# First attention layer: a new order of transfers in the one DMA queue, with one semaphore per turned head

**Profile.** One profiled execution on the slowest core, in us unless ns is written; L12 is line 12 of the kernel. 1 busy time (PEld: TensorE's weight loads), 2 busy tenths in 40 slices (PEclk: granted clock), 3 DMA queues, 4 the chain that ended last, 5 costly groups with the idle time before them and its releaser, 6 DMA issues.

```text
span 4601.1 us, 139180 instructions
## 1 busy us (share of the span) xinstructions
PE 4232.2 (92%) x39172; PEld 3125.5 (68%) x39172; DVE 3924.6 (85%) x12527; ACT 3620.2 (79%) x11400; POOL 2478.6 (54%) x2207
## 2 busy tenths in 40 slices
PE   4557999999999999999999979999999999999999
PEld 0005666666666666666666668888888888888887
DVE  7777888888888888888888868888888888888888
ACT  3436888888888888888888858888888888888887
POOL 3006777777777777777777633333333333333333
PEclk7778999999999999999999989999999999999999
DMA  9885666666666666666666634444444444444443
GB/s 333 324 310 169 205 208 206 210 207 212 205 211 205 211 208 205 211 205 212 204 208 209 201 88 105 106 105 106 107 105 106 106 107 104 106 106 108 103 106 93
DMA packets 780178, 787.33 MB, mean 171 GB/s; under 512 B 108272, under 2 KB 607344, under 8 KB 780144
## 3 DMA queue, kind: packets, MB, share of 16 engines
q1 hardware_dynamic: 780144, 786.93, 55.5%
HBM read 443.75 MB, written 208.67 MB: 142 GB/s over the span
## 4 chain that ended last, share of the span: by engine, by line
PE 50%; DVE 12%; DMA 12%; issue 10%; SPq 8%; POOL 4%; ACT 2%; DVEq 1%; ACTq 0%; POOLq 0%
PE ps L756 11%; PE ps L658 9%; DMA pT_sb<-turned_dram 8%; PE ps L674 5%; PE ps L619 5%; DVE prod L1064 5%; PE ps L804 4%; PE ps L648 4%; PE ps L792 4%; DVE ps L1046 3%; SPq L330 2%; PE ps L608 2%; ACT p_sb L855 2%; PE ps L733 2%; POOL og_sb L474 1%
## 5 line engine op out<-in xcount | busy, mean ns | idle before, releaser
L1046 DVE CUSTOM_DVE_ANT_0 ps<-ps,nbias 128x256 f32<-128x256 f32 x4096 | 1640.4, 448 | 395.6 <-PE ps L619 219.0
L844 ACT ACTIVATE p_sb<-ps,nmax 128x256 f32<-128x256 f32 x2048 | 960.7, 481 | 246.2 <-DVE nmax L1046 238.5
L855 ACT ACTIVATE p_sb<-ps,nmax 128x256 f32<-128x256 f32 x2048 | 946.3, 471 | 175.9 <-DVE nmax L1046 175.9
L1064 DVE STREAM_TRANSPOSE prod<-p_sb 128x256 f32<-128x256 f32 x1024 | 603.9, 630 | 18.1 <-ACT p_sb L855 1.1
L658 PE MATMUL ps<-ident_sb,p_sb 128*128 128x128 f32 x4096 | 615.0, 273 | 0.0
L474 POOL TENSOR_TENSOR og_sb<-gr_sb,prod 128x512 f32<-128x512 f32 x256 | 325.6, 1272 | 514.1 <-DMA prod<-sums_dram 493.9
L1046 DVE DVE_READ_ACCUMULATOR2_ANT nmax<- 128x1 f32 x4096 | 582.8, 142 | 0.0
L648 PE MATMUL ps<-pT_sb,v_sb 128*64 128x256 f32 x4096 | 500.1, 386 | 61.9 <-DMA pT_sb<-turned_dram 60.1
L1106 DVE SCALAR_TENSOR_TENSOR qk_sb<-ps,qk_sb 128x512 f16<-128x512 f32 x768 | 530.9, 691 | 15.4 <-ACT qk_sb L887 9.8
L524 POOL TENSOR_TENSOR ya<-ya,mean_r 128x512 f32<-128x512 f32 x128 | 164.3, 1283 | 648.6 <-DMA ya<-x_dram 642.9
L658 PEld LDWEIGHTS ps<-ident_sb,p_sb 128*128 128x128 f32 x4096 | 479.6, 141 | 12.3 <-ACT p_sb L844 0.4
(11 more groups left out here) (144 smaller groups left out, 9303.3 us busy)
## 6 DMA issues: line engine op xcount, KB each, us to landing
turned_dram<-prod SPq DMA_DIRECT2D x512, 256.0 KB, 2.1
pT_sb<-turned_dram SPq DMA_DIRECT2D x512, 256.0 KB, 3.8
stacked<-qk_sb SPq DMA_DIRECT2D x2048, 64.0 KB, 2.0
prod<-sums_dram SPq DMA_DIRECT2D x512, 128.0 KB, 3.0
x_in<-in_x_dram SPq DMA_DIRECT2D x128, 256.0 KB, 3.0
w_in<-in_ln_w_dram SPq DMA_DIRECT2D x128, 256.0 KB, 3.3
b_in<-in_ln_b_dram SPq DMA_DIRECT2D x128, 256.0 KB, 4.2
x_dram<-x SPq DMA_DIRECT2D x128, 256.0 KB, 2.1
```

The source lines that it names most:

```text
L844: nc.scalar.activation(p_sb[:, h % 4, t, :], psS[h % 2][:, t, :], ACT.Exp, bias=nmax[:, par, 2 * h + t:2 * h + t + 1], scale=-1.0, accum_o ...
L855: nc.scalar.activation(p_sb[:, h, t, :], psS0[h][:, t, :], ACT.Exp, bias=nmax[:, par, 2 * h + t:2 * h + t + 1], scale=-1.0, accum_out=rsum ...
L1046: last = v.tensor_tensor_reduce(bank[:, t, :], bank[:, t, :], nbias[:, h, t, :], 1.0, BIG, ALU.add, ALU.min, nmax[:, par, 2 * h + t:2 * h ...
L1064: last = v.transpose(blocks[:, h, :, t, :].rearrange("p (i u) j -> p i u j", u=JT), p_sb[:, h, t, :].rearrange("p (u j i) -> p i u j", u=J ...
```

**Timings so far.**

| what | value |
|---|---|
| median of 3 runs | 4588.93 us |
| the profiled execution: its own time | 4603.29 us |
| the profiled execution: span | 4601.1 us |
| TensorE matmul busy, whole span | 4232.2 us (92%) |
| VectorE busy | 3924.6 us (85%) |
| ScalarE busy | 3620.2 us (79%) |
| GpSimd busy | 2478.6 us (54%) |
| stores of turned blocks, `turned_dram<-prod` | 512 of 256 KB, median 2.1 us to landing |
| loads of turned blocks, `pT_sb<-turned_dram` | 512 of 256 KB, median 3.8 us to landing |
| spread of the sums, `prod<-sums_dram` | 512 of 128 KB, median 3.0 us to landing |

**Computes.**

```python
# x is (1, 128, 256, 256); NH, C = 4, 64
x = (pair_rep - mu) * jax.lax.rsqrt(var + EPS) * ln_w + ln_b
q, k, v = proj(wq), proj(wk), proj(wv)
g = jax.nn.sigmoid(proj(wg_w) + wg_b.reshape(1, NH, C, 1, 1))
scores = jnp.einsum('bhcij,bhcik->bhijk', q, k) * scale + bias[:, :, None, :, :]
a = jax.nn.softmax(scores, axis=-1)
o = g * jnp.einsum('bhijk,bhcik->bhcij', a, v)
...
return jnp.einsum('oc,bcij->boij', wrep_w, o) + wrep_b.reshape(1, C_Z, 1, 1)
...
x = x + _L0_conv_ref(_gn(x), ...)
x = x + _L1_conv_ref(_gn(x), ...)
```

**Modification.** The two loads of turned blocks of a row move ahead of the three loads of a pair's inputs. The semaphores of stores and loads of turned blocks, so far shared by heads 0 and 1, become one per head, so that the load of head 0 waits for the store of head 0 only. The spread of the sums, which stood behind both stores of the next row's blocks, stands between them.

```diff
-        b_stored = [sem("b_stored0"), sem("b_stored1")]
-        b_loaded = [sem("b_loaded0"), sem("b_loaded1")]
+        b_stored = [[sem(f"b_stored{par}_{h}") for h in range(2)] for par in range(2)]
+        b_loaded = [[sem(f"b_loaded{par}_{h}") for h in range(2)] for par in range(2)]
...
             def store_blocks(r, h, par, half):
                 sp.wait_ge(S0["blk"], r * 2 + h + 1)
                 sp.sem_inc(sp_seen, 1)
-                wait(sp, b_loaded[par], half * 32)
+                wait(sp, b_loaded[par][h], half * 16)
                 sp.dma_start(turned_dram[par, h].rearrange("s (j x) c -> (s j) (x c)", j=32),
-                             blocks[:, h].rearrange("p x t j -> p (x t j)")).then_inc(b_stored[par], 16)
-
-            def load_turned(r, par, half):
-                sp.wait_ge(b_stored[par], half * 32 + 32)
+                             blocks[:, h].rearrange("p x t j -> p (x t j)")).then_inc(b_stored[par][h], 16)
+
+            def load_turned(r, h, par, half):
+                sp.wait_ge(b_stored[par][h], half * 16 + 16)
                 sp.sem_inc(sp_seen, 1)
                 wait(sp, S0["av"], r - 1)
-                for h in range(2):
-                    sp.dma_start(pT_sb[:, par * NH0 + h].rearrange("p t (s c) -> p (t s) c", s=2),
-                                 turned_dram[par, h].rearrange("s (p u) c -> p s (u c)", u=JT)
-                                 ).then_inc(b_loaded[par], 16)
+                sp.dma_start(pT_sb[:, par * NH0 + h].rearrange("p t (s c) -> p (t s) c", s=2),
+                             turned_dram[par, h].rearrange("s (p u) c -> p s (u c)", u=JT)
+                             ).then_inc(b_loaded[par][h], 16)
 
             def row0(b, k, prv, cur, nxt):
                 r = b * 4 + k
+                if cur:
+                    load_turned(r, 0, k % 2, b * 2 + k // 2)
+                    load_turned(r, 1, k % 2, b * 2 + k // 2)
                 if cur and k % 2 == 0 and not (isinstance(b, int) and b * 2 + k // 2 + 2 >= NP):
                     load_pair(b * 2 + k // 2 + 2, k // 2)
                 if cur:
-                    load_turned(r, k % 2, b * 2 + k // 2)
                     store_sums(r, k % 2)
                 if prv and cur and k % 2 == 1 and not (isinstance(b, int) and b * 2 + k // 2 < 1):
                     store_pair(b * 2 + k // 2 - 1, (k // 2 + 1) % 2)
                 if nxt:
-                    for h in range(2):
-                        store_blocks(r + 1, h, (k + 1) % 2, b * 2 + (k + 1) // 2 if cur else 0)
+                    store_blocks(r + 1, 0, (k + 1) % 2, b * 2 + (k + 1) // 2 if cur else 0)
                 if cur:
                     spread_sums(r, k % 2)
+                if nxt:
+                    store_blocks(r + 1, 1, (k + 1) % 2, b * 2 + (k + 1) // 2 if cur else 0)
...
-                pe.wait_ge(b_loaded[par], half * 32 + 32)
+                for h in range(2):
+                    pe.wait_ge(b_loaded[par][h], half * 16 + 16)
...
-                    dve.wait_ge(b_stored[before], half * 32 + 32)
+                    dve.wait_ge(b_stored[before][h], half * 16 + 16)
```

**Estimate beforehand.** The prediction took TensorE to bound the first layer, with small gaps. Removing both waits would save 81 us over 256 rows; counting on about three quarters, 60 us, it forecast 4529 us, with a range of 4485 to 4575 us.

**Effect.** Change in run time: +0.28%.

The changed kernel takes 4604.14 us (median of 15 runs, 4598.22 to 4614.77), the kernel before 4592.25 us (15 runs beside it, 4583.11 to 4602.72). The ratio is 1.0028, with a 95% interval of 1.0019 to 1.0036: slower by 0.3%, where a gain of 1.3% (4588.93 to 4529 us) was forecast. The profiled execution of the changed kernel took 4600.57 us, at a span of 4598.6 us; it is among the fastest of its kernel, and the 4603.29 us of the profiled execution of before are above all 15 timed runs of that kernel, so the two spans don't show the difference. The waits do.

The account below looks back on a forecast made before the run.

Parts of the forecast that it names:

- the weighing of values would stop waiting for the turned blocks: TensorE, first layer: its 50.0 us wait in 79 rows mostly goes, as block loads no longer follow 768 KB of inputs.
- two waits that were to go: TensorE's waits for turned blocks and normalised outputs: together 68.1 us of 1900, 0.32 us a row, 81 us over 256 rows.
- three quarters of them: Share of the gain counted on, 60 us, since the scores' untouched wait for exponentials should take over a part.
- the spread's new place ahead of head 1's store: SyncE's queue: two spread issues of about 0.61 us ahead of head 1's store give back some of the gain.
- the spread itself goes out earlier, which frees GpSimd and then the projection: Earlier sums let GpSimd normalise outputs sooner, easing the output projection's wait of 18.1 us per 1900 us.
- the strongest way to be slower: SyncE stands for the sums, delaying head 1; 0.15 us net TensorE idle in 256 rows gives 4627 us; slower: chance 0.07.

**Why the prediction was wrong.**

**The main cause.** With both moves, SyncE's in-order program has two stands in each row (times in which it stands still) with next to nothing to issue in them, one until the sums have landed and one until head 1's blocks have landed, and so it takes as long as a row and sets the pace. In 1900 us of the first layer SyncE waited 688.3 us for other engines before the change and 81.5 us after it; its waits for landings rose from 28.8 to 633.6 us. When the stand for the sums alone was taken away, by spreading the sums of the row before with every transfer kept, the kernel took 4558.14 us, ratio 0.9913 to the kernel before (0.9896 to 0.9929), where the change took 4604.14 us, ratio 1.0028. And when GpSimd was freed of what it waited for late (the sums left out of its multiplication, the pair's inputs waited for one by one), SyncE waited 2.6 us for engines, and the kernel took 4629.69 us: the queue's program alone fills the rows.

**What was right.** The prediction said that the weighing of values would stop waiting for the turned blocks once their loads stood ahead of a pair's inputs: that wait went from 50.0 us per 1900 us to nothing. With this move alone (and a semaphore per head) the kernel took 4574.9 us, ratio 0.9963 (0.9949 to 0.9977).

**The step that failed.** The prediction added two waits that were to go, 50.0 us of the turned blocks and 18.1 us of the projection, counted on three quarters of them, and priced the spread's new place ahead of head 1's store at two issues of about 0.61 us. In this sum it put SyncE's standing until something has landed at nothing. The issues are that long (1.25 us for both), but the stand in front of them grew from 10.7 to 252.2 us over 213 rows, 1.2 us a row: before the change SyncE had waited for VectorE and stored head 1's blocks in that time. The stand for the landing of the blocks grew from 18.1 to 381.4 us.

**The gain that did not come.** The projection was to gain since "the spread itself goes out earlier, which frees GpSimd and then the projection". GpSimd's wait for the spread did fall, from 413.4 to 64.1 us, but waits of 244.0 us for a pair's inputs and 108.0 us for VectorE's gated outputs took its place. And counted from the store of the sums, the spread goes out earlier only in rows without a pair's loads ahead (2.46 us after the store, 3.54 us before the change); right behind 768 KB of inputs it does not (3.63 us, and 3.45 us before the change). The projection's wait rose from 18.1 to 43.6 us and that of the scores for exponentials from 51.8 to 81.8 us per 1900 us, which together is more than the 50.0 us that were won.

**The danger that was named.** As the strongest way to be slower the prediction named that SyncE stands still until the sums have landed and so holds up head 1's blocks, with 4627 us and a chance of 0.07. That is half of what happened. With the spread moved alone the same stand is there, 112.8 us of it, and the kernel is faster than before. The loss needs the second move as well, and what the two do together the prediction didn't price.

**Two gains that do not add.** The spread moved alone gave 4555.13 us, ratio 0.9919 (0.9903 to 0.9936); the loads moved alone gave 4574.9 us; with neither move, only the semaphores, it was 4595.44 us, ratio 1.0009. Before, the spread, and in every second row the pair's three issues (some 1.3 us) as well, filled the time in which head 1's blocks land, and head 1's store filled that in which the sums land. The spread's move takes away the first and the last of these, the loads' move the pair's issues. After one of them the queue still has time left: with the spread moved alone SyncE waits 341.6 us for engines and 331.9 us for landings, with the loads moved alone 673.9 and 0.9 us. With both it waits 81.5 us for engines and 633.6 us for landings.

**What it was not.** GpSimd's new wait of 244 us for a pair's inputs looked like the cause, and was not: with three separate waits it fell to 28.2 us, and the kernel took 4601.37 us. In its place came a wait of 269.6 us for the spread sums. With the sums left out of GpSimd's multiplication instead, it took 4603.74 us, and with both of these taken away 4629.69 us.

**Where the wait is paid.** The Trainium skill's page "DMA: Bandwidth & Descriptors", section "Anatomy of one DMA — SWDGE (gpsimd) path", states, there for GpSimd's own path, that a wait on a semaphore happens on the issuing sequencer before dispatch. The trace agrees: SyncE itself is what stands, 381.4 and 252.2 us for the two landings. The same page of the Trainium skill, section "Two DMAs through the same engine are not ordered", tells the author to wait for the first transfer's semaphore before issuing one that depends on it. By that rule the two waits have to stay, and only what is issued in them can change. No run here left one out and kept the same data: the run that dropped the one for the sums took another row's sums.

**What stays open.** One more issue of 0.45 us between the spread and head 1's store was expected to cost 50 us or more by this cause, and the kernel took 4592.51 us, ratio 1.0008 (0.9996 to 1.0019). The trace explains why it costs nothing: from the spread's start to the end of head 1's load it is 4.70 and 4.64 us with it (rows behind a pair's loads, and others) and 4.76 and 4.77 us without, and the wait for the landing of the blocks is shorter by 108.6 us. So it is landings more than issues that the queue's program is made of. It doesn't explain why the kernel is some 9 us faster than the change, by the two ratios. Nor is it settled why the kernel that freed GpSimd is slower than the change and not equal to it: its stand for the sums is longer, 337.5 against 252.2 us per 1900 us, but what lengthens it was not tried. And the chain of work that the profile follows back from the last instruction doesn't run through SyncE for the most part in the changed kernel: over the stretch 32.8% of it is put down to "issue", and each line of VectorE, GpSimd and TensorE has less than 7%. Some of that "issue" is a wait for SyncE's transfers: 2.35 us of it from 1503.88 us are what GpSimd's timeline gives as a wait of 2.39 us for a pair's inputs. That SyncE sets the pace rests on its waits and on the runs that changed them, and how much of the pace the engines share with it isn't measured.

**What to carry to other kernels.**

A wait in an in-order queue is paid by all that stands behind it, so a reorder is priced by the stands it creates, and by what used to be issued while the same landing was awaited, not by issue times. Look at how long the queue's engine waits for other engines and for landings: as long as the first is large (688.3 of 1900 us here) it has time to spare, and when it nears zero (81.5 us, and 2.6 us in one run) the queue's program can be what sets the pace. Two moves that use up the same spare time don't add; measure each alone before taking both.

**What the runs showed of the hardware.**

- An issue's length did not go by its bytes: the store of 128 bytes took 0.45 us of SyncE, stores of 256 KB 0.33 to 0.44 us, one spread of 128 KB to 64 partitions about 0.61 us.
- The landing of a 256 KB store went with what was issued ahead of it: median 2.1 us before the change, 2.8 us when every second one stood right behind the spread, and 2.3 us when a store of 128 bytes was issued between the two.
- The store of 16 KB of sums was answered by the spread after 2.46 us on average in rows of the changed kernel without a pair's loads right ahead of it (2.57 us in the row shown), and after 3.63 us in rows with them (3.91 us).
